# Windowed attention over 1,024 tokens: the order of value products and transposes on TensorE

### Which function is being tuned?

```python
def local_attention(q, k, v):
    ...
    bq = q.reshape(b, h, w, WINDOW, d) * QK_SCALE
    bk, bv = (look_around(bk), look_around(bv))
    ...
    sim = jnp.einsum('bhwid,bhwjd->bhwij', bq, bk)
    mask = (i < j) | (i > j + WINDOW) | (j == -1)
    sim = jnp.where(mask, -jnp.finfo(sim.dtype).max, sim)
    attn = jax.nn.softmax(sim, axis=-1)
    out = jnp.einsum('bhwij,bhwjd->bhwid', attn, bv)
```

### What was edited?

In each round the value products of unit u-2 are issued before the transposes of unit u-1 and not behind them. At the end, the value products of the unit before the last are issued ahead of the last unit's transposes. No instruction, buffer, wait or operand is added, taken away or altered; ScalarE's and VectorE's programs are the same.

```diff
                 for u in range(UNITS):
                     if u >= 1 and u + 1 < UNITS:
                         scores(u + 1)
+                    if u >= 2:
+                        weigh(u - 2)
                     if u >= 1:
                         turn(u - 1)
-                    if u >= 2:
-                        weigh(u - 2)
+                weigh(UNITS - 2)
                 turn(UNITS - 1)
-                weigh(UNITS - 2)
                 weigh(UNITS - 1)
```

### Where does the old version spend its time?

The page is one execution under the profiler, slowest core; times in us unless marked ns, Lnnn a source line. Parts: engine busy times, 40 slices in busy tenths (PEclk is TensorE's granted clock), DMA queues, the critical chain, the costliest instruction groups (busy, mean ns, idle before and its releaser), DMA issues. The chain is left out here.

```text
span 2864.8 us, 48046 instructions
## 1 busy us (share of the span) xinstructions
PE 2236.1 (78%) x18931; PEld 993.3 (35%) x19034; DVE 1711.2 (60%) x3243; ACT 1381.5 (48%) x2896; POOL 309.2 (11%) x371
## 2 busy tenths in 40 slices
PE   5784898879886599868343454999999999958998
PEld 2551454435352232233222321222222222215775
DVE  4431766465763777614999427888888888522111
ACT  3351655445553366633000031677777777753333
POOL 2011321030302022310000001000011101100000
PEclk8896999989998699988555576999999999988999
DMA  3332000000001411110000003000001000001000
GB/s 103 92 74 79 1 1 1 1 30 1 1 1 63 122 24 39 35 54 1 3 3 3 3 8 111 1 13 27 4 26 28 27 18 12 32 16 60 1 1 15
DMA packets 42540, 81.25 MB, mean 28 GB/s; under 512 B 13011, under 2 KB 16380, under 8 KB 41164
## 3 DMA queue, kind: packets, MB, share of 16 engines
q1 hardware_dynamic: 42316, 78.18, 9.3%
HBM read 56.66 MB, written 20.45 MB: 27 GB/s over the span
## 5 line engine op out<-in xcount | busy, mean ns | idle before, releaser
L1238 ACT ACTIVATE arena<-psum 128x512 f32<-128x512 f32 (+2 forms) x1472 | 759.5, 584 | 299.7 <-PE psum L756 203.2
L1542 DVE TENSOR_REDUCE m_part<-psum 128x2 f32<-128x1024 f32 (+1 forms) x640 | 743.7, 1204 | 123.4 <-PE psum L723 107.1
L756 PE MATMUL psum<-arena 128*128 128x512 bf16 (+5 forms) x1593 | 447.0, 348 | 31.7 <-DMA arena<-arena 11.8
L785 PE MATMUL psum<-arena 128*32 128x512 f32 (+5 forms) x3392 | 378.7, 530 | 20.3 <-ACT arena L1238 8.4
L723 PE MATMUL psum<-arena 24*128 24x512 bf16 (+5 forms) x1664 | 292.5, 367 | 72.3 <-DVE m_part L1542 33.3
L756 PEld LDWEIGHTS psum<-arena 128*128 128x128 bf16 x1696 | 131.0, 97 | 438.7 <-ACT arena L1238 297.5
L1003 PE MATMUL psum<-arena 64*32 64x32 bf16 x6144 | 63.1, 190 | 177.1 <-issue 102.9
L723 PEld LDWEIGHTS psum<-arena 24*128 24x128 bf16 (+1 forms) x1664 | 72.4, 93 | 290.9 <-issue 150.2
L1984 POOL TENSOR_TENSOR arena<-arena 128x512 f32<-128x512 f32 x64 | 112.9, 1764 | 419.6 <-DVE arena L1659 419.6
L1083 PEld LDWEIGHTS psum<-arena 128*128 128x128 f32 x1024 | 134.7, 192 | 60.8 <-issue 60.3
L1441 ACT ACTIVATE arena<-psum,arena 128x512 f32<-128x512 f32 x128 | 87.9, 687 | 139.1 <-PE psum L1074 139.0
(11 more groups left out here) (252 smaller groups left out, 3110.8 us busy)
## 6 DMA issues: line engine op xcount, KB each, us to landing
parts<-arena SPq DMA_DIRECT2D x72, 256.0 KB, 3.5
arena<-dens SPq DMA_DIRECT2D x32, 512.0 KB
arena<-parts SPq DMA_DIRECT2D x64, 192.0 KB, 5.9
arena<-parts SPq DMA_DIRECT2D x64, 96.0 KB
arena<-in_f_w SPq DMA_DIRECT2D x2, 2048.0 KB
arena<-arena SPq DMA_DIRECT2D x128, 4.0 KB
arena<-in_f_tab SPq DMA_DIRECT2D x1, 2048.0 KB
arena<-in_f_qk SPq DMA_DIRECT2D x2, 1024.0 KB
```

The costliest lines, as they stand in the source:

```text
L756: mm = pe.matmul(dst[:, at:at + q1 - q0], keys_of(r, True, slot, c, slice(kt * P, (kt + 1) * P)), B.Q[a.key_rows(r, True), slot, c, base + ...
L785: mm = pe.matmul(dst[r, q0:q1], B.V[:, b, g, kt, r], p, start=first and k == 0, stop=last and k == len(segs) - 1, skip_group_check=True)
L1238: act.activation(B.PT[:, n % 8, 0:cols], bank[a.logit_banks[n % len(a.logit_banks)]][:, 0:cols], ACT.Exp, scale=a.scale) \
L1542: dve.tensor_reduce(row[:, h0:h1 + 1:h1 - h0], score_ring[r % 2].rearrange("p (r x) -> p r x", r=2)[:, :, 0:x1 - x0], AX_X, ALU.max).then_ ...
```

### How long did it take before?

| | |
|---|---|
| median of 3 runs | 2866.27 us (2861.91 to 2867.52) |
| the profiled execution, its own time | 2866.72 us |
| its span | 2864.8 us |
| mean granted TensorE clock | 0.884 |
| PE busy in the span | 2236.1 us (78%) |
| VectorE (DVE) busy | 1711.2 us (60%) |
| ScalarE (ACT) busy | 1381.5 us (48%) |
| transposes of the four stages (L663) | 480 passes, from 337.3 to 834.6 us |
| value products of the four stages (L679) | 960 passes, from 341.4 to 837.6 us |
| granted clock from 337 to 404 us, and from 775 to 838 us | 1.00 and 1.00 |

### What was expected?

The prediction took TensorE's nearly gapless issue to bound each round, with nothing removed; 5.6 us for tile-shape changes and 1.2 us at stage ends gave +7 us on 2866 us, so 2873 us, range 2864 to 2883.

### Faster or slower?

About level: a run takes 0.50% more time than it did.

| | before | after |
|---|---|---|
| median | 2862.58 us (6 runs, 2856.92 to 2867.52) | 2877.06 us (6 runs, 2873.76 to 2883.07) |
| the profiled execution, its own time | 2866.72 us | 2878.59 us |
| its span | 2864.8 us | 2876.6 us |
| mean granted clock | 0.884 | 0.878 |

The ratio is 1.0050, with a 95% interval of 1.0033 to 1.0066: slower by 14.5 us (9.4 to 18.9).

What follows compares the result with a forecast made beforehand.

Steps and rivals of the forecast that it cites:

- TensorE's issue is the limit of a round: In the steady rounds, TensorE is nearly without a gap: a round is 3.74 us, all PE's, beside a chain about as long.
- the strongest way to the other side: The copy's arrival, not PE's issue, sets each round and hides the shape change; time stays 2866 us (within 0.2%: 0.38).
- One more change of tile shape per round, 0.1 us: Value products between full-array masks and transposes: 0.13 us less 0.03 slack, 0.1 us times 14 rounds times 4 stages, 5.6 us.
- The end of a stage, 0.3 us each: At each stage's end the last transposes wait behind value products, about 0.3 us each, 1.2 us in all.
- The transposes end 1.5 us later, and this still fits: In a round, transposes end near 379.0, about 1.5 us later, still before ScalarE's copy of them at 379.33.

### Why was the prediction right, and where its sum was not?

The forecast was slower, 2873 us with a range of 2864 to 2883; the measured 2877.06 us lie in it. The direction, the bound of a round and the cost of a change of tile shape were right. The sum was +7 us and the outcome +14.5: the end of a stage was mis-sized and a fall of TensorE's clock was missing. That 2873 us lies so near is in part luck: +7 us was added to 2866 us, and the kernel before came out at 2862.6 us over more runs, so the time was missed by 4 us and the change by 7.5.

**The main cause** lies in the stages themselves. From the first stage's start to the fourth's end the profile grew by 13.7 us, and 9.3 of these are the stages' own: 5.5 us in the four ends (12.49 instead of 11.12 us from the last maxima to ScalarE's last copy) and 3.8 us in the steady rounds (3.79 instead of 3.68 us). Each part shows by itself. With the new order but the masks written ahead of the scores, rounds are back at 3.68 us and ends stay at 12.49; this kernel had a ratio of 1.0020 to the one before (0.6 to 10.9 us). With the old order and the masks ahead, rounds are 3.79 us and ends 11.12; it had 1.0014 (0.6 to 7.7 us).

**The second cause, which the prediction did not have, is TensorE's clock.** The new order leaves TensorE with three pauses of 1.00, 0.83 and 0.87 us at the end of a stage, with short blocks between, where before it had pauses of 1.10 and 0.39 us. Behind two of the four ends the granted clock then falls from 2.4 to 1.2 GHz, and the output projection, which the change never touched, runs slower. From a stage's last copy to the next stage's first scores there are three gaps. In the six profiles with the masks behind the scores, the first and the third gap are 56.4 to 56.5 us where the clock stayed up and 57.9 to 58.1 where it fell: a fall costs 1.5 to 1.7 us, and it costs 1.7 us in the two profiles with the masks ahead. By an estimate from these gaps the two falls are 3.3 of the 4.6 us that the gaps grew by; the rest is in the middle gap, which also took 115.0 us (112.2 before) in a filled kernel whose clock stayed up behind that end. Matmuls that nobody reads, placed in the three pauses, brought the changed kernel from 14.5 to 4.4 us over the kernel before (ratio 1.0050 to 1.0015), 10 us less with some 6 us of uncertainty from the two intervals.

The falls don't come with the new order alone. Without filling, the clock fell at 8 of 16 ends in the four kernels with a new loop or a new end, and at 1 of 8 in the two with both old (none in the kernel before, one in that with the masks ahead of the scores); with filling, at 1 of 8. In the Trainium skill, "TensorE: Matmul & The Clock Gate", section "What's actually happening", the gate follows how busy the array has recently been; the runs with filled pauses agree in the main, with 1.00 in place of 0.66 and 0.77 at two stage ends of the changed kernel.

**TensorE's issue is the limit of a round: right.** A round was read as full of TensorE work with little slack, beside a chain through maxima, exponentials and copies that is about as long. The rounds of the kernel after follow from TensorE's sequence without a wait. Had the arrival of the copies alone set them, as in the strongest way to the other side, they would have stayed at 3.68 us. That rival had a part in it, though: before, every second round was 3.73 us and not 3.64, with the transposes starting 0.10 us behind the end of ScalarE's copy. The sequence itself grew by 0.15 us, and 0.05 of that went into this slack, for which the prediction had taken 0.03.

**One more change of tile shape per round, 0.1 us: right in size.** Rounds went from 3.68 to 3.79 us. Writing the masks ahead of the scores gave 3.68 us with the new order of value products and transposes and 3.79 us with the old one: the neighbourhood costs, and not which of the two blocks comes first. The Trainium skill, "TensorEngine Tiling (Array Packing)", section "Key Properties", says: "Changing tiling mode (not just tile) drains the TensorE". The traces agree, with 0.20 us from the start of the last mask to the value products, where the transposes had followed it after 0.11 us when nothing held them up. The prediction multiplied by 14 rounds in four stages, 5.6 us; in the profiles nine rounds per stage are steady, and they cost 3.8 us. In the earlier rounds the scatter hides it.

**The end of a stage, 0.3 us each: mis-sized, and put in the wrong place.** It cost 1.4 us each (12.49 instead of 11.12), 5.5 us and not 1.2. The prediction looked at the last transposes, which now wait behind value products. That reordering alone, in the old loop, costs 0.49 us per stage (11.61 us). The new loop alone, with the old end, gives 12.57 us where the clock stays up, and with it the new end costs nothing more. So the delay comes from the loop's own last round. There TensorE is no longer full, since no scores are left, so the value products of unit 13 put their 1.5 us straight in front of unit 14's transposes; VectorE copies these before it scales the last unit, and the last transposes come 1.46 us later (7.89 instead of 6.43 us after the last maxima) even with the old end.

**"The transposes end 1.5 us later, and this still fits": right in the steady state only.** There ScalarE reaches the copy late enough (transposes from 376.38 us, copy at 377.80). In the drain, where the last units run out with no new scores, nothing covers it. This is the step of the prediction that failed.

**The step from pauses to clock** shows most clearly in a kernel that differs from the changed one in its end alone. With the old end put back behind the new loop, the stage's end was 0.1 us longer than with the new end where the clock stayed up, and yet the kernel took 2890.8 us: behind pauses of 1.00 and 1.86 us the clock fell before the last blocks of three stages, and those ends took 15.1 to 15.5 us. With the pauses filled the same kernel took 2875.04 us, with 12.57 us at all four ends.

**What stays open.** By the profiles the stages' own 9.3 us should remain when the clock is held, but the changed kernel with filled pauses is only 4.4 us (1.4 to 7.4) over the kernel before; four falls at 1.65 us would be 6.6 us, an estimate, and by the medians filling took away 10. The other filled kernel, with the old end, does fit: 9.6 us by its rounds and ends, 11.7 measured (7.7 to 15.5). Filling the pauses of the kernel before was not tried, so it isn't known how much of the gain the old order would have had too. Each kernel was profiled once, so how often the clock falls in it is known from four ends only.

### What carries over to other kernels?

Where an engine is full, a swap of two blocks that wait for the same event can't start the pair of them any earlier; what it did change here is the neighbours (here a change of tile shape, 0.1 us a round) and the drain of the pipeline, which has to be walked through block by block, because the slack of the steady state is gone there. Count the pauses that a new order gives TensorE at the drain, too: behind short pauses close together the clock of the work that follows was halved here at some ends. A few matmuls into a free bank test whether it is the pauses, and the kernel before needs the same test, since its clock may fall there as well.

### What did the runs show of the hardware?

TensorE's clock fell without a long pause: in the kernel with the end undone, pauses of 1.00 and 1.86 us, with 2.6 us of value products and transposes between them, were followed by a granted clock of 0.52 and 0.50. Pauses of 1.10 and 0.39 us at the same place before, in a profile of the same stage, left it at 1.00; but pauses of 1.05 and 0.39 us, in the kernel with the masks ahead of the scores and the old order, were followed by 0.62 and 0.53. The same order in the same kernel did not always bring the fall: the fourth stage of that profile took 12.57 us at its end, as with the pauses filled. A fall behind the end of a stage made the stretch up to the next stage 1.5 to 1.7 us longer (57.9 to 58.1 us instead of 56.4).

Between blocks of different tile shape TensorE lost about 0.1 us: from the start of the last 128x128 mask to 128x128 transposes 0.11 us, to 64-column value products 0.20 us.
